# First attention: one accumulator bank for values and sums, masks of the maxima added by VectorE

## The chip, the cores and the metric

The kernel runs on one core of a Trainium2 chip. The time is that of the device, in microseconds, from the first to the last instruction of the core with what the launch adds; a run's time is one execution, and the time before is the median of three runs. Of a profiled execution the trace gives the start and the length of every instruction.

## The reference

Two layers on x of shape (2, 2048, 256). Layer 0 is a differential attention with 16 heads and a mixture of 8 experts; layer 1 is a linear attention and another mixture of experts. The change lies in the attention of layer 0:

```
Q, K, V = split_heads(X @ W_q.T), split_heads(X @ W_k.T), split_heads(X @ W_v.T)   # 16 heads of 32
Q1, Q2 = Q[..., :16], Q[..., 16:];  K1, K2 likewise
A1 = where(causal, Q1 @ K1.T / 4, -inf);  A2 = where(causal, Q2 @ K2.T / 4, -inf)
attn = softmax(A1) - lam * softmax(A2)
O = attn @ V;  O = O / sqrt(mean(O*O) + eps) * rms_scale * 0.2;  out = O @ W_o.T
```

With the batch there are 32 heads of 2048 queries and 2048 keys, each with two maps (a = 0, 1).

## The kernel before

`attention0` works on one head at a time, 32 in a row. Its queries are cut into four tiles of 512 (`turn`, `tq`); tile tq needs the key blocks of 128 up to the diagonal, 4 (tq + 1) of them. That makes 4 + 8 + 12 + 16 = 40 steps (`STEPS`), numbered k; the last steps of the tiles (`LAST`) are 3, 11, 23 and 39, so step 12 begins tile 2 and step 24 tile 3. In the last four steps of a tile the first `left(k)` columns (0, 128, 256, 384) are masked away.

For each step and each map TensorE computes a score (`score`, L768, 512 queries of bf16 parts against 128 keys), with the mask of a diagonal block added by a small matmul (L772), into a ring of three PSUM banks `ps_s`. ScalarE takes the exponential (L683) into `probs`, a ring of eight steps in SBUF. TensorE multiplies `probs` by the values (`values`, L791): fp32 matmuls with 32 output columns. For a pair of steps four of them go to four strips of 32 partitions of the bank `ps_o` (strip = parity of the step and map), each over up to 512 columns. GpSimd adds the second step of a pair to the first (L638); for each four steps (`QUAD`) TensorE sums these over the keys by a product with ones (`ones`, L809) into another bank, `ps_l`. Each fp32 matmul stands in the trace as two instructions.

At the end of a tile ScalarE copies the two halves of `ps_o` out (`take_values`, L655 and L656) two steps later, VectorE adds them (`add_halves`, L734), and ScalarE copies `ps_l` (`take_total`, L665) five steps later. SyncE stores values (`heads_out`) and sums (`exp_sums`), one DMA each (`store`, L617). The buffers of results have two slots; tile t uses slot t % 2, and `take_total` and `add_halves` wait until what the slot held before is stored.

The maximum of each query is needed before a head's scores. So during head h the scores of head h + 1 are computed the other way round (L820, 80 per head, queries by up to 512 keys), with the diagonal mask added by a matmul (L823), into a ring of three banks `ps_m`, and VectorE reduces each (L708). They are spread over the steps 2 to 31. The maxima are turned, split in three bf16 parts, and sent by three small DMAs into the query stack (L604).

All of a core's transfers here are issued by SyncE, in the order of `step`: in head h first the loads for head h + 2 (seven DMAs, L583 and L586; they wait until head h - 1 has used its scores and values), then the store of tile 3 of head h - 1, then those of tiles 0, 1 and 2 of head h, each as it is done, then the parts of the maxima. Heads 30 and 31 have nothing more to load.

`attention0_out` reads values and sums back, turns them, and finishes the layer; it folds the four sums of a query into two by a matmul with the constant `fold`.

Of the kernel before, what the change touches and what calls it, by code (L numbers as in the profile page):

```python
# [13 lines left out]
F32 = mybir.dt.float32  # L14
# [7 lines left out]
P = 128  # L22
# [22 lines left out]
for _name, _width in (("ident", P), ("ones", P), ("before", P), ("upto", P), ("mask_q", P), ("mask_k", P),  # L45
                      ("iota", P), ("part", 1), ("headof", NE), ("blockdiag", NE * 17), ("tile_of", T * NE),
                      ("expert", NE), ("expert_base", NE), ("fold", 2 * H)):
    CONSTS[_name] = (_at, _at + _width)
    _at += _width
# [3 lines left out]
def constants(np):  # L53
# [21 lines left out]

    put("fold", (p < 4 * H) & (p // 4 * 2 + p % 2 == np.arange(2 * H)[None, :]))
# [29 lines left out]
class Core:  # L106


    def __init__(self, nc, ctx):
# [5 lines left out]
        self.mask_q_bf = sb("mask_q_bf", [P, P], BF16)  # L115
# [51 lines left out]
def setup(nc, core, X, consts, cT, wmod):  # L167

    with stage(nc, "setup") as s:
# [31 lines left out]
        def _(dve):  # L201
# [3 lines left out]
            dve.tensor_copy(core.mask_q_bf[:], core.c("mask_q"))  # L205
# [265 lines left out]
QUAD = 4  # L471
# [19 lines left out]
def attention0(nc, core, qk_parts, v_rows, oT, sums):  # L491
# [10 lines left out]
    with stage(nc, "attention0") as s:  # L502
        RING_P, RING_S, RING_M, RING_O = 2 * QUAD, 3, 3, 2
# [4 lines left out]
        even = s.sb("even_sb", [2 * DV, RING_O, GROUP], F32)  # L508
        odd = s.sb("odd_sb", [2 * DV, RING_O, GROUP], F32)
        out = s.sb("out_sb", [2 * DV, RING_O, GROUP], F32)  # L510
        total = s.sb("total_sb", [P, RING_O, GROUP], F32)
        zeros = s.sb("zeros", [P, P + GROUP], BF16)
# [6 lines left out]
        ps_o = s.ps("ps_o", [P, GROUP])  # L519
        ps_l = s.ps("ps_l", [P, GROUP])  # L520
        names = ("ready", "score_ok", "prob_ok", "values_ok", "pair_ok", "ones_ok", "max_ok", "max_used", "steps",
                 "neg_ok", "parts_ok", "parts_in", "o_taken", "l_taken", "out_ok")
        (ready, score_ok, prob_ok, values_ok, pair_ok, ones_ok, max_ok, max_used, steps, neg_ok, parts_ok,
         parts_in, o_taken, l_taken, out_ok) = (s.sem(n) for n in names)
        loaded = [s.sem(f"loaded{i}") for i in range(STACKS)]
        out_stored = [s.sem(f"out_stored{i}") for i in range(RING_O)]
        total_stored = [s.sem(f"total_stored{i}") for i in range(RING_O)]
        block = s.engines()
        N_STEPS, N_MAX = len(STEPS), len(MAXIMA) + 1
        LOADS = len(RUNS[0]) + len(RUNS[1]) + 1  # L530
        QUADS = N_STEPS // QUAD
# [46 lines left out]
        def _(sp):  # L578
# [30 lines left out]
            def store(head, turn):  # L609
# [4 lines left out]
                for done, stored, to, results in ((out_ok, out_stored, oT, out[:, slot]),  # L614
                                                  (l_taken, total_stored, sums, total[0:P:DV, slot])):
                    wait_apart(sp, done, head * Q_TILES + turn + 1, core.passed)
                    sp.dma_start(to[ds(h, 1), :, tile * GROUP:(tile + 1) * GROUP].rearrange("n e t -> (n e) t"),  # L617
                                 results).then_inc(stored[slot], 16)


            for slot in range(RING_O):
                sp.sem_inc(out_stored[slot], 16)
                sp.sem_inc(total_stored[slot], 16)
            sp.sem_inc(parts_in, 48)
            run(sp, step)
            for slot in range(RING_O):
                sp.wait_ge(out_stored[slot], 16 * (1 + HEADS * Q_TILES // RING_O))
                sp.wait_ge(total_stored[slot], 16 * (1 + HEADS * Q_TILES // RING_O))
# [15 lines left out]
        def _(act):  # L644

            act.sem_inc(o_taken, 1)
            act.sem_inc(l_taken, 1)

            def take_values(head, turn):
                slot = turn % RING_O  # L650

                if not (is_first(head) and turn < RING_O):
                    act.wait_ge(out_ok, head * Q_TILES + turn)
                act.wait_ge(values_ok, head * N_STEPS + LAST[turn] + 1)
                act.activation(odd[:, slot], ps_o[2 * DV:], ACT.Copy)  # L655
                act.activation(even[:, slot], ps_o[0:2 * DV], ACT.Copy).then_inc(o_taken, 1)  # L656

            def take_total(head, turn):
                slot = turn % RING_O
                if isinstance(head, int):  # L660
                    act.wait_ge(total_stored[slot], ((head * Q_TILES + turn) // RING_O + 1) * 16)
                else:
                    act.wait_ge(total_stored[slot], (head * (Q_TILES // RING_O) + turn // RING_O + 1) * 16)
                act.wait_ge(ones_ok, head * QUADS + (LAST[turn] + 1) // QUAD + 2)
                act.activation(total[:, slot], ps_l[:], ACT.Copy).then_inc(l_taken, 1)  # L665

            def step(at_head, after, later):
# [3 lines left out]
                for k in range(N_STEPS):  # L671
                    ended = ends(k, 2)
                    if ended and not (ended[1] and is_first(head)):
                        take_values(head - 1 if ended[1] else head, ended[0])
                    ended = ends(k, QUAD + 1)
                    if ended and not (ended[1] and is_first(head)):
                        take_total(head - 1 if ended[1] else head, ended[0])
                    for a in range(2):
                        act.wait_ge(score_ok, head * 2 * N_STEPS + 2 * k + a + 1)
                        if k % QUAD == 0 and a == 0:  # L680

                            act.wait_ge(ones_ok, head * QUADS + k // QUAD + 1)
                        act.activation(probs[:, k % RING_P, a, left(k):], ps_s[(2 * k + a) % RING_S][:, left(k):],  # L683
                                       ACT.Exp, scale=float(DH) ** -0.5).then_inc(prob_ok, 1)
                if after is None:
                    take_values(head, Q_TILES - 1)
                    take_total(head, Q_TILES - 1)
# [4 lines left out]
        def _(dve):  # L692
# [4 lines left out]
            dve.memset(zeros[:], 0.0)  # L697
# [3 lines left out]
            dve.sem_inc(out_ok, 1)  # L701
# [1735 lines left out]
```

## Time and profile before

| | |
|---|---|
| Time, median of 3 runs | 4359.77 us (4359.03 to 4366.46) |
| The profiled execution's own time | 4362.48 us |
| Its span | 4360.6 us |
| Mean granted clock of TensorE | 0.911 |
| TensorE matmul busy | 3700.6 us (85%) |
| VectorE, ScalarE, GpSimd busy | 2467.0, 1754.4, 1706.6 us |

The span runs from the first to the last instruction of the trace. "Busy" is the time in which an engine had an instruction at work; matmuls overlap, so the length of one is longer than the distance to the next, and the distance between starts tells what one costs. The granted clock is the share of TensorE's 2.4 GHz that the chip let it have; it has two levels, 1.2 and 2.4 GHz.

### The profile page before, as it was taken

What the parts mean: (1) busy time and instruction counts of PE and PEld (TensorE: products, weight loads), DVE (VectorE), ACT (ScalarE), POOL (GpSimd) and SP (SyncE); (2) the same over time, 40 slices, a digit from 0 to 9 for tenths busy, and PEclk for the clock granted to TensorE, in tenths of its full rate; (3) what the DMA queues carried; (4) which work ended last, traced back from release to release, by engine and by line L of the source; (5) the groups of instructions that cost most, each with busy time, mean ns of one, the idle gap of its engine ahead of it and who ended that gap; (6) DMA issues with size and microseconds to landing.
All of it is one profiled execution on the core that took longest, in us unless ns stands there. A gap on an engine that the chain in (4) does not pass through costs nothing. (4 is left out here: it accounts for less than half of the span.)

```text
span 4360.6 us, 69689 instructions
## 1 busy us (share of the span) xinstructions
PE 3700.6 (85%) x21166; PEld 1647.8 (38%) x21231; DVE 2467.0 (57%) x4628; ACT 1754.4 (40%) x3522; POOL 1706.6 (39%) x1117
## 2 busy tenths in 40 slices
PE   6869999999999999999999996753899678896794
PEld 3322333232323232323233323642455445555462
DVE  4456766575757576767676753767211276666102
ACT  2324665666656566666666663110122141111110
POOL 1313555555555555555555554400344231110203
PEclk9978999999999999999999997855899899996897
DMA  4431111111111111111111103210443200001332
GB/s 156 154 120 33 34 37 33 34 35 35 35 35 35 35 35 35 35 36 34 38 33 38 31 9 96 82 40 0 121 91 76 45 24 4 0 0 39 111 111 87
DMA packets 202326, 224.92 MB, mean 52 GB/s; under 512 B 86673, under 2 KB 162706, under 8 KB 195858
## 3 DMA queue, kind: packets, MB, share of 16 engines
q1 hardware_dynamic: 186642, 195.39, 15.3%
q0 software_dynamic: 15360, 25.44, 3.1%
q8 instruction: 175, 2.87, 0.3%
q14 instruction: 149, 1.22, 0.1%
HBM read 139.12 MB, written 80.87 MB: 50 GB/s over the span
## 5 line engine op out<-in xcount | busy, mean ns | idle before, releaser
L638 POOL TENSOR_TENSOR attention_probs<-attention_probs 128x1024 f32<-128x1024 f32 (+2 forms) x640 | 1228.1, 1921 | 1160.2 <-PE attention_ps_o L791 1160.1
L708 DVE TENSOR_REDUCE attention_chunk_max<-attention_ps_m 128x1 f32<-128x512 f32 (+3 forms) x2560 | 1394.2, 604 | 457.4 <-PE attention_ps_m L823 280.6
L683 ACT ACTIVATE attention_probs<-attention_ps_s 128x512 f32<-128x512 f32 (+3 forms) x2560 | 1199.5, 532 | 826.9 <-PE attention_ps_s L772 459.7
L768 PE MATMUL attention_ps_s<-attention_q_stack,attention_k_stack 99*128 99x512 bf16 (+3 forms) x2560 | 821.6, 354 | 91.1 <-ACT attention_probs L683 70.1
L820 PE MATMUL attention_ps_m<-attention_k_stack,attention_q_stack 96*128 96x512 bf16 (+3 forms) x2560 | 772.5, 357 | 48.7 <-DMA attention_v_head<-v_rows 34.5
L791 PE MATMUL attention_ps_o<-attention_probs,attention_v_head 128*32 128x512 f32 (+3 forms) x5120 | 647.4, 558 | 8.6 <-issue 5.0
L768 PEld LDWEIGHTS attention_ps_s<-attention_q_stack,attention_k_stack 99*128 99x128 bf16 x2560 | 234.0, 98 | 668.4 <-ACT attention_probs L683 466.0
L820 PEld LDWEIGHTS attention_ps_m<-attention_k_stack,attention_q_stack 96*128 96x128 bf16 x2560 | 224.9, 97 | 628.7 <-DVE attention_chunk_max L708 490.2
L809 PE MATMUL attention_ps_l<-attention_probs,consts 128*32 128x512 f32 (+1 forms) x2560 | 352.6, 580 | 9.7 <-POOL attention_probs L638 1.0
L734 DVE TENSOR_TENSOR attention_out_sb<-attention_even_sb,attention_odd_sb 64x512 f32<-64x512 f32 x128 | 115.0, 898 | 296.8 <-ACT attention_even_sb L656 290.9
L823 PE MATMUL attention_ps_m<-mask_q_bf,ident_bf 128*128 128x128 bf16 x1024 | 225.5, 223 | 0.0
L772 PE MATMUL attention_ps_s<-mask_k_bf,ident_bf 128*128 128x128 bf16 x1024 | 225.4, 226 | 0.0
L1602 DVE TENSOR_TENSOR experts_hidT<-experts_ps_b,experts_silu 128x512 f32<-128x512 f32 x64 | 44.3, 692 | 236.4 <-ACT experts_silu L1568 236.4
L791 PEld LDWEIGHTS attention_ps_o<-attention_probs,attention_v_head 128*32 128x32 f32 x5120 | 101.9, 109 | 181.9 <-issue 115.8
L1549 POOL DMA_INDIRECT experts_sum<-experts_y_sb,experts_index x64 | 100.8, 1574 | 143.6 <-ACT experts_y_sb L1576 128.9
L383 POOL TENSOR_TENSOR project_parts<-project_rest,project_parts 128x512 bf16<-128x512 f32 x64 | 73.7, 1157 | 192.5 <-ACT project_parts L368 192.4
L2252 DVE TENSOR_SCALAR experts_hidT<-experts_ps_a 128x512 f32<-128x512 f32 x32 | 22.1, 692 | 212.5 <-PE experts_ps_a L2270 212.5
L1985 PE MATMUL linear_ps_a<-linear_qblk,linear_kc 128*128 128x512 f32 x256 | 125.1, 615 | 12.4 <-DVE linear_qblk L1960 7.6
L1888 POOL TENSOR_TENSOR x<-x,linear_y 128x256 f32 (+1 forms) x32 | 24.7, 773 | 275.2 <-DVE linear_y L1946 275.2
L443 PE MATMUL project_ps_o<-project_hT,project_wqkv 128*128 128x512 f32 x256 | 113.7, 602 | 13.0 <-ACT project_hT L357 13.0
L1638 PE MATMUL experts_ps_y<-experts_w,experts_hidT 128*128 128x256 f32 x512 | 114.7, 382 | 10.4 <-DVE experts_hidT L1602 10.4
L1621 PE MATMUL experts_ps_a<-experts_xT,experts_w 128*128 128x512 f32 x256 | 122.0, 599 | 1.4 <-ACT experts_xT L1571 1.4
(283 smaller groups left out, 4108.8 us busy)
## 6 DMA issues: line engine op xcount, KB each, us to landing
qk_parts<-project_parts SPq DMA_DIRECT2D x64, 384.0 KB, 3.0
heads_out<-attention_out_sb SPq DMA_DIRECT2D x128, 128.0 KB, 2.3
out_heads<-heads_out SPq DMA_DIRECT2D x8, 2048.0 KB, 8.2
experts_w<-in_f_w SPq DMA_DIRECT2D x16, 1024.0 KB, 8.3
attention_q_stack<-qk_parts SPq DMA_DIRECT2D x32, 384.0 KB
attention_k_stack<-qk_parts SPq DMA_DIRECT2D x32, 384.0 KB
experts_w<-in_e_w SPq DMA_DIRECT2D x24, 512.0 KB, 4.8
v_rows<-project_v SPq DMA_DIRECT2D x8, 1024.0 KB, 4.2
```

The costliest lines, as they stand in the source:

```text
L638: pool.tensor_tensor(probs[:, to, :, lo:], probs[:, to, :, lo:], probs[:, k % RING_P, :, lo:], ALU.add).then_inc(pair_ok, 1)
L683: act.activation(probs[:, k % RING_P, a, left(k):], ps_s[(2 * k + a) % RING_S][:, left(k):], ACT.Exp, scale=float(DH) ** -0.5).then_inc(pr ...
L708: last = dve.tensor_reduce(chunk_max[:, a, jq, c:c + 1], ps_m[m % RING_M][:, 0:width(m)], AX.X, ALU.max)
L734: dve.tensor_tensor(out[:, slot], even[:, slot], odd[:, slot], ALU.add).then_inc(out_ok, 1)
L768: last = pe.matmul(psum[:, lo:], ks[at][0:WITH_MAX, a, kb * P:(kb + 1) * P], qs[at][0:WITH_MAX, a, tq * GROUP + lo:(tq + 1) * GROUP], star ...
L772: last = pe.matmul(psum[:, lo:lo + P], core.ident_bf[:], core.mask_k_bf[:], start=False, stop=True)
L791: last = pe.matmul(ps_o[strip:strip + DV, lo:], vh[at][:, kb + n], probs[:, (k + n) % RING_P, a, lo:], start=tq > 0 and kb == 0, stop=kb = ...
L809: last = pe.matmul(ps_l[strip:strip + DV, left(k):], core.c("ones")[:, 0:DV], probs[:, k % RING_P, a, left(k):], start=tq > 0 and kb == 0, ...
L820: last = pe.matmul(ps_m[m % RING_M][:, 0:w], qs[at][0:STACK, a, jq * P:(jq + 1) * P], ks[at][0:STACK, a, c * GROUP:c * GROUP + w], start=T ...
L823: last = pe.matmul(ps_m[m % RING_M][:, w - P:w], core.ident_bf[:], core.mask_q_bf[:], start=False, stop=True)
L1621: last = pe.matmul(psum[:], w_up[n][now.at][:, k, m * P:(m + 1) * P], xT[now.part][:, k], start=(k == 0), stop=(k == DC - 1))
L1985: last = pe.matmul(ps_a[hg][:, 4 * n:4 * n + 4].rearrange("p h t -> p (h t)"), kc[1 - at][:, hg], qblk[:, hg, 4 * n:4 * n + 4].rearrange(" ...
```

## The change

One bank, `ps_o`, now holds values and sums of a tile: [strip, values or sums, 2 blocks, 128 queries]. The strips are now (parity of the block of 128 queries, map) instead of (parity of the step, map). Each step therefore has its own four values matmuls, each over two blocks of 128 queries taken 256 apart (`halves`), and the two halves of the output need no adding. The sums are taken per pair of steps (`PAIR`), in the same strips. On the diagonal a strip has two, one or no blocks (`strips`).

One copy on ScalarE (`take`), three steps after the tile's end, replaces the three copies and VectorE's addition. It waits until all of its slot's stores have landed; there are now four stores per tile (values and sums, for each parity), in pieces of 512 bytes. The clearing matmuls for tile 0 go.

The freed bank makes the ring of the maxima four long. Their diagonal mask is no longer added by TensorE: VectorE adds a mask from SBUF and takes the maximum in one instruction, with a wait of its own in front.

TensorE's order changes: maxima stand between the scores, the values of both steps stand together, and the sums of the pair before follow them at once; where a tile begins, these sums go to the very front.

```
-        RING_P, RING_S, RING_M, RING_O = 2 * QUAD, 3, 3, 2
+        RING_P, RING_S, RING_M, RING_O = 8, 3, 4, 2
...
-        ps_o = s.ps("ps_o", [P, GROUP])
-        ps_l = s.ps("ps_l", [P, GROUP])
+        ps_o = s.ps("ps_o", [P, 2, BLOCKS, P])
...
-                for done, stored, to, results in ((out_ok, out_stored, oT, out[:, slot]),
-                                                  (l_taken, total_stored, sums, total[0:P:DV, slot])):
-                    wait_apart(sp, done, head * Q_TILES + turn + 1, core.passed)
-                    sp.dma_start(to[ds(h, 1), :, tile * GROUP:(tile + 1) * GROUP].rearrange("n e t -> (n e) t"),
-                                 results).then_inc(stored[slot], 16)
+                wait_apart(sp, taken, head * Q_TILES + turn + RING_O, core.passed)
+                for half in range(2):
+                    rows = slice(half * 2 * DV, (half + 1) * 2 * DV)
+                    sp.dma_start(oT[ds(h, 1), :, tile * GROUP:(tile + 1) * GROUP].rearrange(
+                        "n e (u v t) -> v (n e) u t", v=2, t=P)[half], results[rows, slot, 0]).then_inc(stored[slot], 16)
+                    sp.dma_start(sums[ds(h, 1), :, tile * GROUP:(tile + 1) * GROUP].rearrange(
+                        "n e (u v t) -> v (n e) u t", v=2, t=P)[half],
+                        results[half * 2 * DV:(half + 1) * 2 * DV:DV, slot, 1]).then_inc(stored[slot], 16)
...
+            def take(head, turn):
                 slot = turn % RING_O
                 if isinstance(head, int):
+                    act.wait_ge(stored[slot], ((head * Q_TILES + turn) // RING_O + 1) * (STORES * 16))
                 else:
+                    act.wait_ge(stored[slot], (head * (Q_TILES // RING_O) + turn // RING_O + 1) * (STORES * 16))
+                act.wait_ge(values_ok, head * N_STEPS + LAST[turn] + 1)
+                act.wait_ge(ones_ok, head * PAIRS + (LAST[turn] + 1) // PAIR + RING_P // PAIR)
+                act.activation(results[:, slot], ps_o[:], ACT.Copy).then_inc(taken, 1)
...
                     for a in range(2):
+                        ended = ends(k, 3)
+                        if a == 0 and ended and not (ended[1] and is_first(head)):
+                            take(head - 1 if ended[1] else head, ended[0])
                         act.wait_ge(score_ok, head * 2 * N_STEPS + 2 * k + a + 1)
...
+                    w, to = width(m), chunk_max[:, a, jq, c:c + 1]
+                    if c == jq // GT:
+                        wait_apart(dve, max_ok, after * N_MAX + m + 1, core.passed)
+                        last = dve.tensor_tensor_reduce(ps_m[m % RING_M][:, 0:w], ps_m[m % RING_M][:, 0:w],
+                                                        mask_wide[:, GROUP - w:], 1.0, -3.0e38, ALU.add, ALU.max, to)
...
-            def clear(psum):
-
-                pe.matmul(psum[:], zeros[:, 0:P], zeros[:, P:], start=True, stop=False)
+            def strips(k):
+
+                first = left(k) // P
+                for half in range(2):
+                    block = (first - half + 1) // 2
+                    if block < BLOCKS:
+                        for a in range(2):
+                            yield (half * 2 + a) * DV, half, a, block
+
+            def halves(k, a, half, block):
+                return probs[:, k % RING_P, a].rearrange("p (u v t) -> p u v t", v=2, t=P)[:, block:, half]
...
+                if kb % PAIR == 0:
+                    pe.wait_ge(prob_ok, head * 2 * N_STEPS + 2 * k + 4)
                 if kb == 0:
 
+                    pe.wait_ge(taken, head * Q_TILES + turn + RING_O)
+                for strip, half, a, block in strips(k):
+                    last = pe.matmul(ps_o[strip:strip + DV, 0, block:], vh[at][:, kb], halves(k, a, half, block),
+                                     start=kb == 0, stop=False, tile_position=(0, strip), skip_group_check=True)
+                last.then_inc(values_ok, 1)
...
-                    if diagonal:
-                        last = pe.matmul(ps_m[m % RING_M][:, w - P:w], core.ident_bf[:], core.mask_q_bf[:],
-                                         start=False, stop=True)
...
+                    begins = STEPS[k][2] == 0
...
+                    if begins:
+                        sums_before()
                     if more:
                         score(head, at, k + 2, 0)
+                        maxima(after, other, items[:third])
                         score(head, at, k + 2, 1)
+                        maxima(after, other, items[third:2 * third])
                         score(head, at, k + 3, 0)
...
                     values(head, at, k)
+                    values(head, at, k + 1)
+                    if not begins:
+                        sums_before()
+                    if more:
+                        score(head, at, k + 3, 1)
...
                     last = pe.matmul(ps_l[:, j].rearrange("p h a -> p (h a)"), total[place][:, j * P:(j + 1) * P],
-                                     core.c("fold")[0:4 * H], start=True, stop=True)
+                                     core.c("ident")[0:2 * H, 0:2 * H], start=True, stop=True)
```

## Rows read from the trace of the kernel before

**Rows 1.** Busy time by stretches: start:end, length, busy (instructions), then clock, DMA, GB/s.

```profile
core 0: us, PE busy (x) PEld busy (x) DVE busy (x) ACT busy (x) POOL busy (x), PEclk, DMA share, GB/s
421.40:2521.00 2099.60, 1995.68 (x13486) 640.72 (x13543) 1398.93 (x2581) 1271.23 (x2669) 1113.12 (x580) 0.97 0.14 35
...
1591.50:1595.00 3.50, 3.50 (x18) 0.42 (x18) 0.00 (x0) 0.43 (x2) 1.81 (x1) 0.54 0.56 127
1614.90:1650.90 36.00, 35.88 (x242) 11.44 (x242) 29.73 (x54) 21.67 (x45) 20.73 (x10) 1.00 0.06 14
1614.90:1659.90 45.00, 44.51 (x307) 13.86 (x307) 31.56 (x59) 26.87 (x56) 27.91 (x14) 1.00 0.05 12
```

**Rows 2.** Timeline of GpSimd: start, length, then the instruction; last adds of three heads.

```profile
421.38 0.73 POOL L638 TENSOR_TENSOR attention_probs<-attention_probs 128x256 f32<-128x256 f32 x1 [0.40 <-PE attention_ps_o L791]
...
1588.09 0.73 POOL L638 TENSOR_TENSOR attention_probs<-attention_probs 128x256 f32<-128x256 f32 x1 [0.40 <-PE attention_ps_o L791]
...
2521.04 0.73 POOL L638 TENSOR_TENSOR attention_probs<-attention_probs 128x256 f32<-128x256 f32 x1 [0.40 <-PE attention_ps_o L791]
```

**Rows 3.** Timeline of SyncE's queue in one head.

```profile
1588.26 2.15 SPq L583 DMA_DIRECT2D attention_q_stack<-qk_parts  x3
...
1593.52 20.21 SPq L617 DMA_DIRECT2D heads_out<-attention_out_sb  x1
1614.00 0.63 SPq L617 DMA_DIRECT2D exp_sums<-attention_total_sb  x1
1614.99 0.53 SPq L617 DMA_DIRECT2D heads_out<-attention_out_sb  x1
1615.78 0.55 SPq L617 DMA_DIRECT2D exp_sums<-attention_total_sb  x1
```

**Rows 4.** SyncE's queue, the same store in the first and last of 29 heads; its landing.

```profile
426.92 21.07 SPq L617 DMA_DIRECT2D heads_out<-attention_out_sb  x1
...
2453.76 20.38 SPq L617 DMA_DIRECT2D heads_out<-attention_out_sb  x1
...
DMA to landing us min/median/max: 2.3/2.3/27.3
```

**Rows 5.** Timeline of ScalarE in that head; what the sums' copy waited for, times.

```profile
1611.91 0.59 ACT L655 ACTIVATE attention_odd_sb<-attention_ps_o 64x512 f32<-64x512 f32 x1 [0.58 <-PE attention_ps_o L791]
...
1617.94 0.60 ACT L665 ACTIVATE attention_total_sb<-attention_ps_l 128x512 f32<-128x512 f32 x1 [0.65 <-PE attention_ps_l L809]
...
  DMA exp_sums<-attention_total_sb: 9.1, 5
```

**Rows 6.** Timeline of TensorE between tile 1 and tile 2 of that head.

```profile
1611.21 0.62 PE L791 MATMUL attention_ps_o<-attention_probs,attention_v_head 128*32 128x256 f32 x8
1611.77 0.61 PE L820 MATMUL attention_ps_m<-attention_k_stack,attention_q_stack 96*128 96x512 bf16 x2
...
1614.57 0.38 PE L768 MATMUL attention_ps_s<-attention_q_stack,attention_k_stack 99*128 99x512 bf16 x1
1614.88 1.06 PE L791 MATMUL attention_ps_o<-attention_probs,attention_v_head 128*32 128x512 f32 x8
1615.88 0.50 PE L820 MATMUL attention_ps_m<-attention_k_stack,attention_q_stack 96*128 96x512 bf16 x2
1616.22 0.22 PE L823 MATMUL attention_ps_m<-mask_q_bf,ident_bf 128*128 128x128 bf16 x1
1616.28 0.38 PE L768 MATMUL attention_ps_s<-attention_q_stack,attention_k_stack 99*128 99x512 bf16 x1
```

**Rows 7.** VectorE's groups by line and shape: count, busy us, mean ns, idle before.

```profile
L708 DVE TENSOR_REDUCE attention_chunk_max<-attention_ps_m 128x1 f32<-128x512 f32 x1792 | 1150.9, 683 | 219.3 <-PE attention_ps_m L820 168.3 <-PE attention_ps_m L823 42.5
...
L734 DVE TENSOR_TENSOR attention_out_sb<-attention_even_sb,attention_odd_sb 64x512 f32<-64x512 f32 x128 | 115.0, 898 | 296.8 <-ACT attention_even_sb L656 290.9 <-DMA heads_out<-attention_out_sb 5.9
...
L1602 DVE TENSOR_TENSOR experts_hidT<-experts_ps_b,experts_silu 128x512 f32<-128x512 f32 x64 | 44.3, 692 | 236.4 <-ACT experts_silu L1568 236.4
...
L1210 DVE SCALAR_TENSOR_TENSOR gates_scaled<-x,gates_mean_var,rows 128x256 f32<-128x256 f32 x64 | 26.8, 481 | 0.6
```

More of the change, by code:

```diff
@@ L46 @@
                       ("iota", P), ("part", 1), ("headof", NE), ("blockdiag", NE * 17), ("tile_of", T * NE),
[L47 removed]
+                      ("expert", NE), ("expert_base", NE)):
     CONSTS[_name] = (_at, _at + _width)
@@ L507, in attention0 @@
         probs = s.sb("probs", [P, RING_P, 2, GROUP], F32)
[L508 to L512, printed above, removed]
+        results = s.sb("results_sb", [P, RING_O, 2, BLOCKS, P], F32)
+        mask_wide = s.sb("mask_wide", [P, GROUP], F32)
         chunk_max = s.sb("chunk_max", [P, 2, K_TILES, Q_TILES], F32)
@@ L685, in step @@
                 if after is None:
-                    take_values(head, Q_TILES - 1)
-                    take_total(head, Q_TILES - 1)
+                    take(head, Q_TILES - 1)
             run(act, step)
@@ L794, in values @@
-                last.then_inc(values_ok, 2)
-            def ones(head, quad):
-                turn, tq, kb = STEPS[quad * QUAD]
-                pe.wait_ge(pair_ok, head * (N_STEPS // 2) + (quad + 1) * (QUAD // 2))
-                if kb == 0:
-                    pe.wait_ge(l_taken, head * Q_TILES + turn + 1)
-                    if tq == 0:
-                        clear(ps_l)
-                for pair in range(QUAD // 2):
-                    k = quad * QUAD + 2 * pair
-                    for a in range(2):
-                        strip = (2 * pair + a) * DV
-                        last = pe.matmul(ps_l[strip:strip + DV, left(k):], core.c("ones")[:, 0:DV],
-                                         probs[:, k % RING_P, a, left(k):], start=tq > 0 and kb == 0,
-                                         stop=kb == GT * tq, tile_position=(0, strip))
+                    pe.wait_ge(taken, head * Q_TILES + turn + RING_O)
@@ new lines, in values, with ones @@
+                for strip, half, a, block in strips(k):
+                    last = pe.matmul(ps_o[strip:strip + DV, 0, block:], vh[at][:, kb], halves(k, a, half, block),
+                                     start=kb == 0, stop=False, tile_position=(0, strip), skip_group_check=True)
+                last.then_inc(values_ok, 1)
+            def ones(head, pair):
+                k = pair * PAIR
+                turn, tq, kb = STEPS[k]
+                pe.wait_ge(pair_ok, head * PAIRS + pair + 1)
+                for strip, half, a, block in strips(k):
+                    last = pe.matmul(ps_o[strip:strip + DV, 1, block:], core.c("ones")[:, 0:DV],
+                                     halves(k, a, half, block), start=False, stop=kb == GT * (tq + 1) - PAIR,
+                                     tile_position=(0, strip), skip_group_check=True)
@@ L879, in step @@
                 if after is None:
-                    ones(head, QUADS - 1)
+                    ones(head, PAIRS - 1)
             run(pe, step)
```

125 lines of the change are left out of this document (39 added, 86 removed).

## The prediction

> **What bounds the kernel now.** I first took the busy time by stretches. In the 2,099.6 us from the end of head 0 to the end of head 29, TensorE is busy for 1,995.68 us at a granted clock of 0.97; VectorE has 1,398.93, ScalarE 1,271.23, GpSimd 1,113.12 [rows 1]. So inside a head TensorE's work sets the pace. The end of a head I read off GpSimd: its narrow last add (256 columns) starts when the head's last values are done. From 421.38 to 2521.04 these are 29 heads [rows 2], 72.4 us each. I call this moment T0; for head 17 of the trace it is 1588.09.
>
> Next I read the queue that SyncE issues from, for that head [rows 3]. At T0 the wait for the old head's scores and values ends, and the loads for the head after next go out, from 1588.26. Behind them stands the store of the old head's last tile (slot 1). Its issue begins at 1593.52 and takes 20.21 us: it ends at 1613.73, 25.6 us after T0. The sums follow at 1614.00. This is in every head that loads: the first and the last of the 29 show 21.07 and 20.38 us [rows 4]; over the 29, the issue ends 26.5 us after T0 in the mean (24.9 to 30.2). A store lands 2.3 us after an ordinary start of its issue (median), at worst 27.3 [rows 4].
>
> Now nothing has to hurry. The copies of tile 1's values out of PSUM (L655, L656) wait for no store of slot 1; in this head they run at 1611.91, 23.8 us after T0, before the store is even issued. Only the copy of the sums (L665) waits for its slot, and it comes at 1617.94, 29.8 us after T0 [rows 5]. Even so it met the store late 5 times, 9.1 us in all [rows 5]. That is the whole margin.
>
> TensorE reaches the first values of tile 2 (step 12) at 1614.88, 26.8 us after T0 [rows 6]; of 29 such rows one stands there, and their mean is 27.0. The remainder of the head, step 12 to the next T0, is 45.0 us here [rows 1] and 72.4 - 27.0 = 45.4 in the mean.
>
> **What the change removes, adds and moves.**
>
> *The wait.* One copy per tile, `take`, replaces three. It stands in front of the exponentials of step 14 and wants all four stores of its slot. For tile 1 these are the stores of the old head's last tile, still behind the loads. TensorE's values of step 12 now wait for `take`, since their accumulator is the bank that it reads. So step 12 can't begin before: 26.5 us (first store's issue, mean) plus three more issues. In the rows sums start 0.27 after and take 0.63, and two issues in a row are 0.79 apart (1614.99 to 1615.78) [rows 3]; together about 2.5. Landing is 1.8 after the last issue (2.3 less the 0.5 of the issue), the copy 0.60 [rows 5], semaphores an estimated 0.1: 31.5 us after T0, against 27.0. Behind `take` on ScalarE stand the exponentials; TensorE has three score buffers, fills them and stands; VectorE empties four banks of maxima; GpSimd has no pair to add. Everything gained between T0 and step 12 is lost in this stall: the two clears, 13 masks, and ScalarE's copies at the head's start. Without it `take` would be wanted some 24 us after T0. For unknown landing and issue times of 512-byte pieces I keep 30 to 33.
>
> *The remainder on TensorE.* A block of 512 fp32 columns takes 1.00 us to the next matmul's start (1614.88 to 1615.88), one of 256 columns 0.56 (1611.21 to 1611.77), and 0.09 is lost in front (1614.57 to 1614.88 less 0.22 for a score) [rows 6]. So 256 columns cost 0.45 and a block 0.19. Now a pair of steps has values 1.09 and half a block of sums 0.55: 1.64. After the change it has two times 256 columns of values and 256 of sums, one behind the other: 3 x 0.45 + 0.19 = 1.54. If each paid as a block of its own, 3 x 0.65 = 1.95. The streams of four strips have the same length in both. I take the lower price, as the two passes inside one block already follow each other without the 0.19. Over the remainder: now 12 blocks of 1.09, two of 0.65, 7 of sums, 22.0 us. After: 20 full steps, 8 diagonal ones (two of four at half), 12 pairs of sums, 15 starts: about 19.8 to 20.5. Bound above: 24.5. The 19 mask matmuls of the maxima there cost 0.06 each (1616.22 to 1616.28) [rows 6], 1.1 us. I take 2.5 us off, the bounds being 3.3 off and 1.4 on.
>
> *The clock.* At 1591.50 to 1595.00, after TensorE's gaps at the head's start, the clock was 0.54 with TensorE busy throughout [rows 1], half speed. The mean of 0.97 means 2.2 us lost per head. After the change the long gap stands in front of step 12, so the slow stretch falls into the remainder, where TensorE is the bound: I add 2.5 (bounds 0 and 3.5). The remainder stays at 45.4.
>
> *VectorE.* 32 of 80 maxima per head become a two-input operation with a mask in SBUF. The trace has none with an output and a maximum at once. A reduction of 512 columns has 683 ns; two inputs from PSUM and SBUF 692; the three-operand form 481 for 256 columns [rows 7]. So a wide one costs 0 to 0.28 more; with 19 in the remainder, 0 to 3.3 us. I take 0.1 each, 2 us. Two adds of 0.9 (L734) go there [rows 7]. VectorE is busy 29.73 of the 36 us in which maxima run [rows 1]: it stays covered by TensorE and adds nothing. The separate semaphore wait is inside that slack.
>
> *At nothing:* fewer copies on ScalarE (1,271 of 2,100 us); the last tile's `take` at a head's start; two more stores per tile (their SyncE time is counted above where it matters); half the sums in the second stage and its `ident` for `fold`; the lost constants.
>
> *Four banks for maxima, one for results.* Between the last values of tile 1 and the first of tile 2 TensorE has 3.7 us of other work (1611.21 to 1614.88) [rows 6], and a copy of 0.60 with the sums in front fits into it; so I count no evacuation but the waiting one. The Trainium skill, page Perfetto Trace Analysis, section Optimizing Tensor Performance, wants independent groups to rotate through banks so that emptying one overlaps the next. By that rule all 128 copies would lie open, 77 us more; by the row, none but those that wait for a store.
>
> **Sum.** Per head 31.5 + 45.4 = 76.9 against 72.4: +4.5, times 29 heads: +130. Heads 0, 30 and 31 have no such store behind loads and gain some 3 each: -10. The profiled execution took 4,362.5 us (span 4,360.6), 2.7 over the median of the runs; 4,362.5 + 120 - 2.7 gives 4,480.
>
> **Rivals.**
> 1. *The stores are in time, and the change is faster.* Place: slot 1 at tile 1. It needs the last store landed 24 us after T0. Then the remainder gains 2.5 and the front about 2.7 (clears 0.4, masks 0.8, two copies of 0.6, less clock loss): 5.2 x 32 = 170, 4,190. Against it: the blocked issue alone ends at 24.9 or later in all 29 heads.
> 2. *The stall is short and the restart at full clock.* Step 12 at 30.0, remainder 42.9: 72.9, so 4,365 (4,350 to 4,405). For it: issues behind the blocked one may be quick. Against: gaps of under 2 us at a head's start already bring a slow stretch behind them [rows 1].
> 3. *VectorE becomes the bound of the maxima.* If the new operation took twice the reduction's time, 19 of them add 8 us to 29.7 - 1.8, some 3 past the cover: 4,565. The three-operand row, 0.28 over, speaks against twice.
> 4. *Every small fp32 block pays its 0.19.* The remainder is 3.9 longer than counted: 4,590.
>
> **How the numbers follow.** Forecast 0.65 (own range 4,410 to 4,540, from 30.5 to 32.5 for step 12 and 1.3 us either way in the remainder); rival 1 0.08, rival 2 0.10, rival 3 0.09, rival 4 0.08. About 0.2% (9 us) is what a measurement can tell from no change. Slower: 0.65 + 0.09 + 0.08 + half of rival 2 = 0.87; same 0.03; faster 0.08 + 0.02 = 0.10. The range 4,375 to 4,590 leaves out rival 1, half of rival 2 and the top of rival 4.
>
> **What would show it.** Right: ScalarE's single copy of tile 1 is released by the store's DMA in some 29 heads, 30 to 32 us after T0, with TensorE idle for 5 us or more in front of step 12 and a clock near 0.5 behind it; T0 to T0 near 77. Wrong at the wait: the copy is released by TensorE. Wrong at the blocks: the spacing of 256-column blocks in a row isn't about 0.45. Wrong at VectorE: TensorE waits for maxima.

## The result, and the profile after

The changed kernel takes 4,440.7 us (median of four runs, 4,428.36 to 4,449.09) against 4,359.4 for the kernel before beside it (4,355.14 to 4,366.46): ratio 1.0183, interval 1.0155 to 1.021. It is slower, as forecast, by 81 us instead of 120. The profiled execution took 4,440.87 us, its span is 4,439.0 and its mean granted clock 0.887.

Busy time by stretches of the changed kernel, columns as in [rows 1]: heads 1 to 29, then parts of head 17.

```profile
core 0: us, PE busy (x) PEld busy (x) DVE busy (x) ACT busy (x) POOL busy (x), PEclk, DMA share, GB/s
427.10:2611.30 2184.20, 1921.66 (x19061) 840.84 (x19061) 1348.72 (x3393) 1191.70 (x2437) 1113.46 (x581) 0.93 0.13 34
1632.50:1655.00 22.50, 21.77 (x226) 9.86 (x227) 15.33 (x42) 13.38 (x30) 10.52 (x8) 1.00 0.29 75
1655.00:1663.30 8.30, 0.78 (x5) 0.19 (x2) 2.12 (x5) 0.58 (x2) 0.00 (x0) 0.83 0.15 43
1663.40:1667.00 3.60, 3.60 (x21) 1.23 (x22) 0.69 (x1) 2.17 (x5) 1.58 (x1) 0.50 0.19 44
1663.40:1706.70 43.30, 42.60 (x428) 18.57 (x428) 29.00 (x71) 26.96 (x54) 27.89 (x13) 0.96 0.05 11
```

In heads 1 to 29 TensorE has 74 us less busy time than in [rows 1], in a stretch 85 us longer. In head 17 it works steadily for 22.5 us, stands for some 8, with 0.78 us of work in 8.30, and restarts at half clock (0.50).

The timeline of the changed kernel at that place: GpSimd, SyncE's queue, ScalarE, TensorE.

```profile
425.38 2.50 POOL L636 TENSOR_TENSOR attention_probs<-attention_probs 128x768 f32<-128x768 f32 x2 [0.25 <-PE attention_ps_o L773]
...
1630.74 2.50 POOL L636 TENSOR_TENSOR attention_probs<-attention_probs 128x768 f32<-128x768 f32 x2 [0.26 <-PE attention_ps_o L773]
...
2611.33 0.72 POOL L636 TENSOR_TENSOR attention_probs<-attention_probs 128x256 f32<-128x256 f32 x1 [0.58 <-PE attention_ps_o L773]
...
1638.01 21.06 SPq L614 DMA_DIRECT2D heads_out<-attention_results_sb  x1
1659.27 0.60 SPq L616 DMA_DIRECT2D exp_sums<-attention_results_sb  x1
1660.08 0.66 SPq L614 DMA_DIRECT2D heads_out<-attention_results_sb  x1
1660.94 0.55 SPq L616 DMA_DIRECT2D exp_sums<-attention_results_sb  x1
...
1662.72 0.60 ACT L654 ACTIVATE attention_results_sb<-attention_ps_o 128x512 f32<-128x512 f32 x1 [8.37 <-DMA exp_sums<-attention_results_sb]
...
1655.40 0.38 PE L745 MATMUL attention_ps_s<-attention_q_stack,attention_k_stack 99*128 99x512 bf16 x1
1663.37 1.93 PE L773 MATMUL attention_ps_o<-attention_probs,attention_v_head 128*32 128x256 f32 x16 [7.59 <-ACT attention_results_sb L654]
...
1668.20 1.07 PE L773 MATMUL attention_ps_o<-attention_probs,attention_v_head 128*32 128x256 f32 x16
1669.09 0.61 PE L783 MATMUL attention_ps_o<-attention_probs,consts 128*32 128x256 f32 x8
1669.64 0.39 PE L745 MATMUL attention_ps_s<-attention_q_stack,attention_k_stack 99*128 99x512 bf16 x1
```

Two of GpSimd's adds stand together in the first two rows. T0 is the start of the second, 0.73 before the end [rows 2]: 427.15 after head 0, and 1632.51 for head 17. To 2611.33 the 29 heads take 75.32 us each (72.40 before). The old head's last stores are four now, again behind the loads [rows 3]; their issues end at 1661.49. `take` starts at 1662.72, the values of step 12 at 1663.37, 30.9 us after T0.

Waits of the changed kernel in heads 1 to 29: who waited for whom, us in all, times, longest.

```profile
ACT attention_results_sb L654 <- DMA exp_sums<-attention_results_sb: 212.7, 29, 11.3
PE attention_ps_o L773 <- ACT attention_results_sb L654: 194.7, 50, 10.6
```

ScalarE waited for the store in all 29 heads, 7.33 us each on average; TensorE's own wait is nearly as long. [rows 5] had 9.1 us in 5.

VectorE's groups of the changed kernel, as [rows 7].

```profile
L699 DVE TENSOR_REDUCE attention_chunk_max<-attention_ps_m 128x1 f32<-128x512 f32 x1536 | 1001.0, 685 | 390.5 <-PE attention_ps_m L793 388.9
L695 DVE CUSTOM_DVE_ANT_0 attention_ps_m<-attention_ps_m,attention_mask_wide 128x512 f32<-128x512 f32 x256 | 179.5, 701 | 19.6 <-PE attention_ps_m L793 19.6
L695 DVE DVE_READ_ACCUMULATOR2_ANT attention_chunk_max<- 128x1 f32 x1024 | 144.9, 142 | 0.0
```

Mask and maximum are two instructions, 701 + 142 = 843 ns at 512 columns, 0.16 us more than a reduction.

### The profile page after: what moved, and what is told of

It is laid out like the page before. It is cut to its first block and busy times, and to the rows that moved or that the text cites. A ratio compares the mean times of both kernels' runs of the same rounds, so it can differ in the third digit from the quotient of the medians.

```text
span 4439.0 us, 84285 instructions
## 1 busy us (share of the span) xinstructions
PE 3626.5 (82%) x27309; PEld 1874.1 (42%) x27311; DVE 2410.6 (54%) x5524; ACT 1663.5 (37%) x3266; POOL 1705.5 (38%) x1117
## 5 line engine op out<-in xcount | busy, mean ns | idle before, releaser
L669 ACT ACTIVATE attention_probs<-attention_ps_s 128x512 f32<-128x512 f32 (+3 forms) x2560 | 1252.0, 536 | 914.5 <-PE attention_ps_s L745 463.2
L699 DVE TENSOR_REDUCE attention_chunk_max<-attention_ps_m 128x1 f32<-128x512 f32 x1536 | 1001.0, 685 | 390.5 <-PE attention_ps_m L793 388.9
L745 PE MATMUL attention_ps_s<-attention_q_stack,attention_k_stack 99*128 99x512 bf16 (+3 forms) x2560 | 897.6, 363 | 55.9 <-issue 29.1
L773 PE MATMUL attention_ps_o<-attention_probs,attention_v_head 128*32 128x256 f32 (+1 forms) x9728 | 666.8, 380 | 196.1 <-ACT attention_results_sb L654 195.4
L695 DVE CUSTOM_DVE_ANT_0 attention_ps_m<-attention_ps_m,attention_mask_wide 128x128 f32<-128x128 f32 (+3 forms) x1024 | 497.1, 498 | 432.4 <-PE attention_ps_m L793 431.0
L773 PEld LDWEIGHTS attention_ps_o<-attention_probs,attention_v_head 128*32 128x32 f32 x9728 | 270.7, 113 | 485.8 <-ACT attention_results_sb L654 195.2
L783 PE MATMUL attention_ps_o<-attention_probs,consts 128*32 128x256 f32 (+1 forms) x5120 | 405.8, 366 | 6.1 <-POOL attention_probs L636 2.7
L783 PEld LDWEIGHTS attention_ps_o<-attention_probs,consts 128*32 128x32 f32 x5120 | 164.5, 110 | 131.6 <-POOL attention_probs L636 77.9
L1579 DVE TENSOR_TENSOR experts_hidT<-experts_ps_b,experts_silu 128x512 f32<-128x512 f32 x64 | 44.2, 691 | 238.9 <-ACT experts_silu L1545 238.9
L654 ACT ACTIVATE attention_results_sb<-attention_ps_o 128x512 f32<-128x512 f32 x128 | 76.9, 601 | 218.6 <-DMA exp_sums<-attention_results_sb 212.7
L695 DVE DVE_READ_ACCUMULATOR2_ANT attention_chunk_max<- 128x1 f32 x1024 | 144.9, 142 | 0.0
```

The lines of the kernel that those rows point to most:

```text
L695: last = dve.tensor_tensor_reduce(ps_m[m % RING_M][:, 0:w], ps_m[m % RING_M][:, 0:w], mask_wide[:, GROUP - w:], 1.0, -3.0e38, ALU.add, ALU ...
L699: last = dve.tensor_reduce(to, ps_m[m % RING_M][:, 0:w], AX.X, ALU.max)
L745: last = pe.matmul(psum[:, lo:], ks[at][0:WITH_MAX, a, kb * P:(kb + 1) * P], qs[at][0:WITH_MAX, a, tq * GROUP + lo:(tq + 1) * GROUP], star ...
L773: last = pe.matmul(ps_o[strip:strip + DV, 0, block:], vh[at][:, kb], halves(k, a, half, block), start=kb == 0, stop=False, tile_position=( ...
L783: last = pe.matmul(ps_o[strip:strip + DV, 1, block:], core.c("ones")[:, 0:DV], halves(k, a, half, block), start=False, stop=kb == GT * (tq ...
```

## The experiments

Times are medians, with the ratio to the kernel before and its interval. The last two columns are T0 to step 12 and step 12 to the next T0, read from the trace in head 17 (marked *: head 18, since head 17 of that run has a slow stretch in front that its neighbour has not). One head is not the mean: over heads 1 to 29 front and remainder are 27.0 and 45.4 before, 31.1 and 44.2 in the changed kernel, and 24.5 and 41.7 with four slots, where 10 of the 29 heads have a stretch at the lower clock in front of step 12.

| Kernel | us | ratio | front | remainder |
|---|---|---|---|---|
| before | 4,359.4 | 1 | 26.8 | 45.0 |
| changed | 4,440.7 | 1.0183 (1.0155 to 1.021) | 30.9 | 43.3 |
| four slots | 4,171.7 | 0.9559 (0.9543 to 0.9575) | 23.2 | 41.4 |
| store in front of the loads | 4,174.5 | 0.9565 (0.9549 to 0.9581) | 23.1* | 41.5* |
| before, with the wait | 4,560.7 | 1.0453 (1.0427 to 1.0479) | 31.6 | 46.7 |
| before, mask moved | 4,335.9 | 0.9943 (0.9926 to 0.996) | 26.5 | 44.4 |
| four slots, mask on TensorE | 4,218.3 | 0.9675 (0.9659 to 0.9691) | 23.5 | 42.2 |
| four slots, three banks | 4,405.3 | 1.0097 (1.0082 to 1.0112) | 25.4 | 46.3 |
| four slots, three banks, old place | 4,271.4 | 0.98 (0.9781 to 0.9819) | 24.1 | 43.7 |
| four slots, four banks, old place | 4,149.7 | 0.9522 (0.9503 to 0.9541) | 22.6 | 41.5 |
| four slots, sums apart | 4,194.6 | 0.9614 (0.96 to 0.9629) | 22.7* | 42.8* |
| four slots, store first | 4,168.1 | 0.9555 (0.954 to 0.957) | 22.8 | 41.4 |

**Four slots.**

```
-        RING_P, RING_S, RING_M, RING_O = 8, 3, 4, 2
+        RING_P, RING_S, RING_M, RING_O = 8, 3, 4, 4
```

> The changed kernel with four slots for the results (RING_O = 4) in place of two, nothing else. Theory (the copy of tile 1 waits for a store that stands behind the loads): with four slots tile 1 has a slot of its own that was stored almost a head ago, so the wait goes; the 29 heads become like head 30 of the changed kernel, which has no loads in front of its store: 64 to 66 us instead of 75.3, so 4,110 to 4,190 us, granted clock near 0.97 inside the heads. Rival A (the one bank for values and sums must be emptied in front of every tile, whatever is stored): nothing changes, 4,440. Rival B (VectorE's two-input maxima or the fp32 blocks of 256 columns are what costs): nothing changes, 4,440; if half of the loss is theirs, 4,280 or more.

4,171.7 us: 269 less, as the theory has it, and rivals A and B fall. Stretches of this kernel, heads 1 to 29 and head 17:

```profile
424.10:2344.50 1920.40, 1847.87 (x19059) 823.47 (x19061) 1345.23 (x3393) 1188.62 (x2437) 1113.51 (x581) 0.99 0.15 38
1485.10:1508.30 23.20, 22.47 (x229) 10.03 (x229) 16.03 (x43) 14.76 (x33) 10.54 (x8) 1.00 0.28 75
1508.30:1549.70 41.40, 40.81 (x429) 18.15 (x428) 30.35 (x75) 26.16 (x53) 27.84 (x13) 1.00 0.08 19
```

Its timeline, SyncE and ScalarE in head 17, and its waits:

```profile
1490.57 20.75 SPq L614 DMA_DIRECT2D heads_out<-attention_results_sb  x1
...
1506.93 0.60 ACT L654 ACTIVATE attention_results_sb<-attention_ps_o 128x512 f32<-128x512 f32 x1
```

```profile
PE attention_ps_o L773 <- ACT attention_results_sb L654: 4.3, 21, 0.3
```

The store stands in the queue for 20.75 us as before, and nobody cares: the copy runs at 1506.93, before the store's issue ends (1511.32), with no wait in front. The clock is 0.99, and a head takes 1920.4 / 29 = 66.2 us. The stall with its slow restart cost 75.3 - 66.2 = 9.1 us a head.

**Store in front of the loads**, two slots as in the changed kernel.

```
             def step(head, after, later):
...
+                if head is not None and not is_first(head.n):
+                    store(head.n, 0)
                 if later is not None:
...
-                for turn in range(Q_TILES):
-                    if head is not None and not (is_first(head.n) and turn == 0):
+                for turn in range(1, Q_TILES):
+                    if head is not None:
                         store(head.n, turn)
```

> The changed kernel, still with two slots, but SyncE issues the four stores of the old head's last tile before the loads of the head after next. Theory: the stores land within 10 us of the end of the old head, long before tile 1 is copied, and the gain is that of four slots within 1%: 4,110 to 4,230; the loads come some 5 to 8 us later, which nobody waits for. Rival C (two slots are too few in any order, since a tile's stores take longer than a tile): the wait moves to another tile and less than half of the 300 us comes back, 4,290 or more. Rival A (emptying the bank): 4,440.

4,174.5 us, the same as four slots within the interval. So two slots are enough: the order in the queue is the cause. SyncE's queue of this kernel in head 18:

```profile
1555.68 0.71 SPq L616 DMA_DIRECT2D heads_out<-attention_results_sb  x1
1556.57 0.61 SPq L618 DMA_DIRECT2D exp_sums<-attention_results_sb  x1
1557.39 0.64 SPq L616 DMA_DIRECT2D heads_out<-attention_results_sb  x1
1558.22 0.56 SPq L618 DMA_DIRECT2D exp_sums<-attention_results_sb  x1
1559.31 2.18 SPq L580 DMA_DIRECT2D attention_q_stack<-qk_parts  x3
1561.70 2.08 SPq L580 DMA_DIRECT2D attention_k_stack<-qk_parts  x3
1563.97 0.50 SPq L583 DMA_DIRECT2D attention_v_head<-v_rows  x1
1564.81 20.74 SPq L616 DMA_DIRECT2D heads_out<-attention_results_sb  x1
```

The long issue is not gone: it has passed to whatever comes next behind the loads, here the store of tile 0, whose slot nobody wants before tile 2. The packets of the trace show what it lasts for. In head 18 the loads' packets (8,192 and 128 bytes, sizes that no store has) run on behind the loads' short issues, and in each of the 29 heads of this kernel the long issue ends 0.90 to 0.95 us before the loads' last packet does; in the changed kernel it is 0.90 to 0.95 too. The issue lasts until the loads are nearly through, whichever store it belongs to.

**The wait alone**, in the kernel before.

```
             def take_values(head, turn):
...
+                act.wait_ge(total_stored[slot], (head * (Q_TILES // RING_O) + turn // RING_O + 1) * 16)
                 act.wait_ge(values_ok, head * N_STEPS + LAST[turn] + 1)
```

> The kernel before with one wait more and nothing else: the copy of a tile's values out of PSUM (L655) also waits until the sums that its slot held before are stored, as the single copy of the changed kernel does. Theory: the copy of tile 1 then runs at 29 us after the end of the old head instead of 24, step 12 begins at 30.5 instead of 27.0, and a slow stretch of the clock follows that costs 2.4 more: 29 times 5 to 6 us, 4,480 to 4,540. If the clock does not fall, 4,440 to 4,470. Rival A (what costs is the one bank and not the wait): no change, 4,360.

4,560.7 us: the wait alone makes the kernel before slower, by more than I expected. Timeline of this kernel, ScalarE and TensorE, head 17 (T0 1686.98):

```profile
1715.04 0.59 ACT L659 ACTIVATE attention_odd_sb<-attention_ps_o 64x512 f32<-64x512 f32 x1 [6.34 <-DMA exp_sums<-attention_total_sb]
1715.65 0.59 ACT L660 ACTIVATE attention_even_sb<-attention_ps_o 64x512 f32<-64x512 f32 x1
...
1716.78 0.61 PE L772 MATMUL attention_ps_s<-attention_q_stack,attention_k_stack 99*128 99x512 bf16 x1 [5.76 <-ACT attention_probs L687]
1717.18 1.06 PE L824 MATMUL attention_ps_m<-attention_k_stack,attention_q_stack 96*128 96x512 bf16 x2
1718.03 0.63 PE L772 MATMUL attention_ps_s<-attention_q_stack,attention_k_stack 99*128 99x512 bf16 x1
```

The copy runs at 28.1, near what I had. But TensorE stands at a score, which wants an exponential behind the copies, and then has two scores and two maxima to do at half clock (0.50 from 1716.7 to 1718.6) before step 12 at 1718.59. I had left out this chain from ScalarE to the score: 31.6 instead of 30.5. In the mean of the 29 heads step 12 stands at 32.2 and the remainder is 46.5: 5.2 and 1.0 more than before, 6.3 us a head where I had 5 to 6.

**The mask**, moved to VectorE in the kernel before; and moved back to TensorE in the kernel with four slots.

```
-                    dve.wait_ge(max_ok, after * N_MAX + m + 1)
-                    last = dve.tensor_reduce(chunk_max[:, a, jq, c:c + 1], ps_m[m % RING_M][:, 0:width(m)], AX.X,
-                                             ALU.max)
+                    if c == jq // GT:
...
+                        last = dve.tensor_tensor_reduce(ps_m[m % RING_M][:, 0:w], ps_m[m % RING_M][:, 0:w],
+                                                        mask_wide[:, GROUP - w:], 1.0, -3.0e38, ALU.add, ALU.max, to)
...
-                    if diagonal:
-                        last = pe.matmul(ps_m[m % RING_M][:, w - P:w], core.ident_bf[:], core.mask_q_bf[:],
-                                         start=False, stop=True)
```

> The kernel before with only the mask of the maxima moved from TensorE to VectorE (the two-input operation that masks and takes the maximum at once), three banks for the maxima as before. Theory: 32 matmuls of 0.06 us go from TensorE in a head, VectorE pays some 0.1 us more for each and stays covered: 1 to 2 us per head less, 4,290 to 4,335. Rival D (VectorE is so near to being the bound that its longer operation, with a wait of its own, costs more than the matmuls save): 4,360 to 4,420.

> The kernel with four slots (4,172 us), with the masks of the maxima back on TensorE and plain reductions on VectorE. Theory: in the remainder of a head the 19 masks cost 0.03 to 0.06 us each and the 13 in front as much; 1.0 to 1.9 us per head more, 4,200 to 4,230. Rival D (VectorE's two-input operation with its second instruction holds TensorE up more than the matmuls did): no change or faster, 4,150 to 4,180.

4,335.9 and 4,218.3 us. Moving the mask gains 25 us in the old kernel (4,361.2 beside it; one us short of the range) and moving it back costs 47 in the new one, inside it. In the remainder the 19 masks are worth 45.0 - 44.4 = 0.6 us and 42.2 - 41.4 = 0.8, some 0.04 each. Rival D falls.

**The fourth bank**, and the place of the maxima: three banks with four slots; then the maxima back where the kernel before has them, with three banks and with four.

```
-        RING_P, RING_S, RING_M, RING_O = 8, 3, 4, 4
+        RING_P, RING_S, RING_M, RING_O = 8, 3, 3, 4
```

```
                         score(head, at, k + 2, 0)
-                        maxima(after, other, items[:third])
                         score(head, at, k + 2, 1)
-                        maxima(after, other, items[third:2 * third])
+                    maxima(after, other, items[:third])
+                    if more:
                         score(head, at, k + 3, 0)
...
+                    maxima(after, other, items[third:2 * third])
                     if more:
                         score(head, at, k + 3, 1)
```

> The kernel with four slots (4,172 us), with three banks for the maxima in place of four. Theory F (the fourth bank takes waits for VectorE away; the maxima's share of TensorE's time from step 12 on fell from 10.77 us with three banks and the old order to 9.79 with four and the new): 1 to 1.5 us per head more, 4,200 to 4,225. Rival G (it is the new order that does it, with scores between the maxima): within 10 us of 4,172.

> The kernel with four slots and three banks for the maxima (4,405 us), with the maxima put back where the kernel before has them: a third behind the first two scores, two thirds behind the values and sums, around the last score. Theory (three banks are enough only where VectorE gets the time of the values between two thirds; between the scores the third bank is wanted too soon): most of the 233 us that the fourth bank was worth comes back, 4,210 to 4,300. Rival J (three banks are too few in either place, now that the rest of TensorE's work is shorter): 4,370 to 4,410.

> The kernel with four slots and four banks (4,172 us), with the maxima where the kernel before has them. Theory (the place alone costs only the order's waits on scores): 4,175 to 4,240; then bank and new place are each worth little alone, and only the new place without the bank is dear. Rival K (the new place is worth most of what TensorE gained beyond the fp32 blocks and the masks, some 1.5 us a head from step 12 on and as much in front): 4,250 to 4,290.

The fourth bank is worth 4,405.3 - 4,171.7 = 234 us in the new place and 4,271.4 - 4,149.7 = 122 in the old one, far more than I expected. The new place itself costs 134 with three banks and 22 with four. Theory F is right in sign and four to eight times too small. G and J fall, and K too; with four banks the old place is faster than either theory had it. TensorE's timeline with three banks, new place (in brackets the idle time in front, and who ended it):

```profile
1641.42 0.39 PE L793 MATMUL attention_ps_m<-attention_k_stack,attention_q_stack 96*128 96x512 bf16 x1 [0.26 <-DVE attention_chunk_max L699]
...
1645.38 0.28 PE L793 MATMUL attention_ps_m<-attention_k_stack,attention_q_stack 96*128 96x256 bf16 x1 [0.37 <-DVE attention_chunk_max L699]
```

Its waits in heads 1 to 29 (428.8 to 2568.5):

```profile
PEld attention_ps_m L793 <- DVE attention_chunk_max L699: 270.5, 580, 0.6
PEld attention_ps_m L793 <- DVE attention_chunk_max L695: 138.0, 291, 0.7
PE attention_ps_m L793 <- DVE attention_chunk_max L699: 74.3, 290, 0.4
PE attention_ps_m L793 <- DVE attention_chunk_max L695: 41.3, 145, 0.4
```

And the same with four banks, new place (the kernel with four slots):

```profile
PEld attention_ps_m L793 <- DVE attention_chunk_max L699: 91.8, 290, 0.5
PEld attention_ps_m L793 <- DVE attention_chunk_max L695: 13.0, 58, 0.3
PE attention_ps_m L793 <- DVE attention_chunk_max L699: 12.1, 58, 0.2
```

With three banks the waits of TensorE and of its weight loads for VectorE add up to 18 us a head (524.1 / 29), with four to 4 (116.9 / 29). Part of a weight load's wait is covered by the matmul in front: a head became 73.8 - 66.2 = 7.6 us shorter, not 14. In the old place the same waits are 481.6 us with three banks and 190.7 with four. Why the new place needs the fourth bank more than the old one is not shown by a run.

**Sums apart.** The sums go from behind the values to the end of the step.

```
                     values(head, at, k + 1)
-                    if not begins:
-                        sums_before()
...
                     maxima(after, other, items[2 * third:])
+                    if not begins:
+                        sums_before()
```

> The kernel with four slots (4,172 us), with the sums of a pair moved from right behind the values to the end of the step, so that the fp32 blocks stand apart. Theory: each block that stands alone pays 0.19 us at its start; 16 of 20 in a head get one, 3 us per head more: 4,240 to 4,290. Rival H (a start costs nothing that other work does not cover): within 10 us of 4,172.

4,194.6 us: 23 more, neither theory. Waits of the kernel with four slots, then of this one:

```profile
PEld attention_ps_o L783 <- POOL attention_probs L636: 68.1, 221, 0.5
```

```profile
PEld attention_ps_o L783 <- POOL attention_probs L636: 24.7, 87, 0.4
```

The later place takes away (68.1 - 24.7) / 29 = 1.5 us a head of waits for GpSimd's pairs, so the run's time doesn't price a block's start by itself. Its timeline does:

```profile
1597.35 1.07 PE L773 MATMUL attention_ps_o<-attention_probs,attention_v_head 128*32 128x256 f32 x16
1598.35 0.39 PE L745 MATMUL attention_ps_s<-attention_q_stack,attention_k_stack 99*128 99x512 bf16 x1
...
1598.83 0.64 PE L783 MATMUL attention_ps_o<-attention_probs,consts 128*32 128x256 f32 x8
1599.41 0.39 PE L745 MATMUL attention_ps_s<-attention_q_stack,attention_k_stack 99*128 99x512 bf16 x1
```

Apart, values take 1.00 and sums 0.58 to the next matmul's start, 1.58 together; in one block in the changed kernel 1.44 (1668.20 to 1669.64). With 0.09 in front of the second block that makes some 0.2 for a start, as expected. Of the 3.0 us a head 1.5 are given back by GpSimd's waits and 0.7 show in the time; where the last 0.8 went stays open.

**Four slots and the store first.** Both edits from above.

> The kernel with four slots (4,172 us) and the store of the old head's last tile in front of the loads as well. Theory (nobody waits for a store any more once the slot is free): within 10 us of 4,172. Rival (the stuck store still costs something elsewhere, for example by sending its pieces among the loads): 4,120 to 4,160.

4,168.1 us, within 10 of four slots: one remedy is enough. The fastest kernel of the study is the one with four slots, four banks and the old place, 4,149.7 us, 4.8% under the kernel before.

## Why the prediction was right, and where it was not

**The wait: right, in place and size.** Step 12 was forecast 31.5 us after T0; the mean of the 29 heads is 31.14. The first issue ends at 26.83 in the mean (26.5 taken); the other three end 1661.49 - 1659.07 = 2.4 later (2.5). The copy follows 1662.72 - 1661.49 = 1.2 after the last issue, where I had 1.8 for the landing and an estimated 0.1 for semaphores, which no row shows by itself: that is the difference. One reading was loose: that the copy at 1611.91 in the kernel before runs "before the store is even issued". The issue had begun at 1593.52; it ended at 1613.73. Four slots and the store in front show the cause from two sides, the wait alone from a third.

**The clock: right.** The restart is at 0.50, and over the 29 remainders the trace has 5.2 us at the lower level on average: at half speed 2.6 us lost, 2.5 forecast. With no stall (four slots) head 17's remainder shows 1.00. Rival 2, a restart at full clock, falls.

**The remainder: right in direction, mis-sized.** Forecast 45.4 - 2.5 + 2.5 = 45.4; the mean is 75.32 - 31.14 = 44.18. The term that was off is TensorE's saving: at full clock the remainder went from 45.0 to 41.4, 3.6 less and not 2.5. Three of its parts were wrong and partly cancelled, so it is in part luck that the sum came as near as it did:
- the masks, counted at 1.1, are worth 0.6 to 0.8;
- with the mask moved and three banks in the old place the remainder stands at 44.4; the new blocks (with the single copy, the pairs and four slots) bring it to 43.7. That is 0.7, where I had 1.4. The price of a block was right: 1668.20 to 1669.64 is 1.44, with 0.09 in front 1.53 against 1.54 counted, so rival 4 falls;
- the fourth bank of the maxima is the step that failed: "Four banks for maxima, one for results" prices only the one bank for results, and the sum has nothing for the fourth. It brings 43.7 to 41.5, 2.2 us in the old place, and 46.3 to 41.4, 4.9, in the new one.

What I had not weighed stands in the waits of the kernel before, heads 1 to 29:

```profile
PEld attention_ps_m L820 <- DVE attention_chunk_max L708: 431.1, 728, 3.6
```

I had read VectorE's 29.73 busy us of 36 [rows 1] as slack. But a ring of three ties every maximum of TensorE to VectorE's reduction three maxima earlier. With TensorE's own waits (8.8) these are 439.9 us. With only the mask moved they are 506.8, with the new blocks, four slots and three banks in the old place 481.6, and the fourth bank brings them to 190.7. So with three banks they did not fall when TensorE had less to do. That what is saved on TensorE turns into this wait is my reading of it; no run shows it apart, as VectorE's masked operation became longer at the same time. By the two runs with four slots the change without the fourth bank would have had a remainder some 4.9 us longer, outside my own range of 1.3 either way; with two slots that was not run.

The Trainium skill, page Perfetto Trace Analysis, section Optimizing Tensor Performance, has independent groups rotate through banks so that emptying overlaps. For `ps_o`, where I set it against the trace, the runs agree with the trace: emptying the one bank cost TensorE 4.3 us in 29 heads (four slots), where 116 open copies of 0.60 would be 70. For `ps_m` the runs agree with the rule (524.1 us of waits with three banks, 116.9 with four), and there I did not apply it.

**VectorE: right in price, not as slack.** 0 to 0.28 per wide operation, taken at 0.1, measured at 0.16; rival 3 falls. My sign of an error there, TensorE waiting for maxima, came out smaller than before: 117.2 us in 29 heads against 439.9. That is the fourth bank's doing, not the slack's.

**Heads 0, 30 and 31** gained more than 3 each. By T0, head 30 went from 2592.79 - 2521.04 = 71.8 to 2675.64 - 2611.33 = 64.3, which is the changed kernel without stall. The three together gained 18 us, not 10.

**Rival 1** was no forecast for this kernel, but the price of its cure: 4,190 against 4,171.7.

**The sum.** Of the 41 us between 4,482 (4,362.5 + 120) and 4,440.87, the 29 heads make 29 x (76.9 - 75.32) = 46 and heads 0, 30, 31 some 8. Against them stand 10 us by which attention began later (first values at 364.74, before 354.85) and 2 by which the rest behind attention took longer (from the last T0 to the end 1,708.4, before 1,706.3). That places the 41 us within 1. The 10 need not be an effect of the change: up to attention the kernel with the wait alone is the kernel before, and in it the first values start at 361.79.

## What to carry to other kernels

When a buffer's release is moved to an earlier place, look for who releases it in the queue: a store behind a head's loads is late by the loads' time, and either two slots more or issuing it in front of the loads was worth 6% here. When a change frees a bank, price the ring that it joins: count the waits of the producer on the consumer of that ring, also those that look covered, for a saving next to them can run into them. A change of several edits can lose by one and gain by the rest: with the wait gone this one was 4.4% faster than before, and with the maxima back in their old place as well 4.8%.

## What the runs showed of the hardware

Unexpected was that the place of TensorE's maxima between other matmuls was worth 134 us with three banks and 22 with four, with the same instructions. And the 20 us of an issue belong to the place behind the loads and not to one transfer: with the store first, the store took 0.71 us and the next behind the loads 20.74, and in 29 of 29 heads that issue ended 0.90 to 0.95 us before the loads' last packet.
